# Three of the first six sums x + 0.01 tanh(x) moved from VectorE to TensorE, and late scalings put ahead of late statistics

**Profile.** The page is one execution under the profiler, slowest core; times in us unless marked ns, Lnnn a source line. Parts: engine busy times, 40 slices in busy tenths (PEclk is TensorE's granted clock), DMA queues, the critical chain, the costliest instruction groups (busy, mean ns, idle before and its releaser), DMA issues. The chain is left out here.

```text
span 1527.1 us, 63939 instructions
## 1 busy us (share of the span) xinstructions
PE 1485.9 (97%) x22603; PEld 1156.6 (76%) x22603; DVE 1392.0 (91%) x3311; ACT 1224.0 (80%) x2912; POOL 1331.1 (87%) x1305
## 2 busy tenths in 40 slices
PE   7899999999999999999999999999896999999998
PEld 7777777777777777777777777777785888888887
DVE  6699999999999999999999999999789999999998
ACT  3788888888888888888888888888346888788886
POOL 2499999999999999999999999999688888888887
PEclk9999999999999999999999999999887999999999
DMA  5300000000000000000000000001021000000001
GB/s 120 106 8 7 7 8 8 7 7 8 8 7 7 8 7 7 8 8 7 7 8 8 7 7 8 7 7 26 7 55 24 0 0 0 0 0 0 0 0 42
DMA packets 21721, 21.68 MB, mean 14 GB/s; under 512 B 12092, under 2 KB 19498, under 8 KB 21321
## 3 DMA queue, kind: packets, MB, share of 16 engines
q1 hardware_dynamic: 19852, 19.81, 4.8%
q0 software_dynamic: 800, 0.91, 0.2%
q10 hardware_dynamic: 1044, 0.64, 0.2%
HBM read 14.43 MB, written 6.92 MB: 14 GB/s over the span
## 5 line engine op out<-in xcount | busy, mean ns | idle before, releaser
L758 DVE SCALAR_TENSOR_TENSOR y<-ps,negb,abar 128x375 f32<-128x375 f32 x820 | 459.4, 602 | 22.0 <-PE ps L656 2.2
L634 PE MATMUL ps<-AThi,y0hi 64*128 64x150 f16 (+1 forms) x4920 | 446.5, 218 | 0.2 <-DVE y L758 0.2
L634 PE MATMUL ps<-ATlo,y0hi 64*128 64x150 f16 (+1 forms) x4920 | 446.6, 215 | 0.0
L634 PE MATMUL ps<-AThi,y0lo 64*128 64x150 f16 (+1 forms) x4920 | 446.3, 215 | 0.0
L710 POOL TENSOR_TENSOR y0lo<-y_whole,y0hi 128x384 f16<-128x384 f32 x410 | 375.2, 915 | 37.8 <-ACT y_whole L683 12.4
L724 POOL TENSOR_TENSOR y<-y 128x370 f32<-128x370 f32 x410 | 400.8, 977 | 1.0 <-DVE y L758 1.0
L1340 POOL TENSOR_TENSOR rs<-var,expo 128x8 f32<-128x8 f32 x180 | 314.1, 1755 | 48.2 <-DVE var L1407 48.2
L681 ACT ACTIVATE y0hi<-ps 128x384 f16<-128x384 f32 x410 | 219.1, 534 | 135.3 <-PE ps L616 135.3
L656 PE MATMUL ps<-z_whole,W1s 128*128 128x375 f32 x820 | 313.7, 504 | 0.0
L690 ACT ACTIVATE z_whole<-ps 128x375 f32<-128x375 f32 x615 | 294.8, 540 | 0.7 <-PE ps L634 0.6
L765 DVE TENSOR_REDUCE pooledT<-y 128x380 f32 (+1 forms) x410 | 223.1, 545 | 51.0 <-POOL y L724 50.8
(11 more groups left out here) (190 smaller groups left out, 2474.9 us busy)
## 6 DMA issues: line engine op xcount, KB each, us to landing
z_static<-z_rows SPq DMA_DIRECT2D x410, 18.0 KB
xs<-in_x_v SPq DMA_DIRECT2D x5, 720.7 KB, 9.1
z_rows<-zp SPq DMA_DIRECT2D x12, 240.0 KB
h_rows<-h SPq DMA_DIRECT2D x16, 96.0 KB, 1.8
h2r<-h_rows SPq DMA_DIRECT2D x6, 256.0 KB, 2.6
out<-h2r SPq DMA_DIRECT2D x6, 256.0 KB, 2.3
z_rows<-zp POOLq DMA_DIRECT2D x3, 240.0 KB, 2.9
h<-in_txt SPq DMA_DIRECT2D x1, 512.0 KB, 4.6
```

The source lines that it names most:

```text
L634: last = nc.tensor.matmul(ps[:, Z1B + 2 * p + j, f0 * V:f0 * V + w], y[rows, par, p, t * C:(t + 1) * C], a[rows, BAND0[t]:BAND0[t] + w], s ...
L758: nc.vector.scalar_tensor_tensor(y1[:, par, 2 * p + i].rearrange("p f v -> p (f v)"), ps[:, Y1B[p][i], 0:GV], negb1[:, 0:1], abar[:].rearr ...
```

**Timings so far.**

| what | before |
|---|---|
| time, median of 3 runs (lowest to highest) | 1528.01 us (1527.78 to 1529.67) |
| profiled execution: its own time / its span | 1528.88 us / 1527.1 us |
| busy share of the span: PE, DVE, ACT, POOL | 97%, 91%, 80%, 87% |
| opening of the last stage: first tanh to first tanh of the second pass | 1150.88 to 1166.58 us |
| share of the chain that ended last that lies on PE | 24% |

**Computes.**

```python
def step(h, _):
    h = h + 0.01 * jnp.tanh(h)
    h = h * jax.nn.sigmoid(h)
    h = _layernorm(h, ln_w, ln_b)
    h = jnp.einsum('bsc,dc->bsd', h, W) + b
    return (h, None)
x, _ = jax.lax.scan(step, x, None, length=N_ITERS)   # N_ITERS = 30
...
h = h + _L0_ffn_ref(_layernorm(h, axis=-1), ...)
```

**Patch.** For chunks 2, 3 and 4 of the first pass TensorE makes the sum in the chunk's PSUM bank: the identity times x (which starts the bank), then `pct` times tanh(x), added to it. VectorE's sum of these chunks is dropped, their SiLU reads the bank, and the semaphore of the sums is split in one per engine. On VectorE, at step 3, the scaling of chunk 4 is put ahead of the statistics and centring of chunk 5.

```diff
@@ -1257,7 +1257,7 @@
     x0_ready = sem("x0_ready")
     x_ready = sem("x_ready")
     th_done = sem("th_done")
-    y0_made = sem("y0_made")
+    y0_made = [sem("y0_made_by_vector"), sem("y0_made_by_tensor")]
     y_ready = [sem("y_ready_by_tensor"), sem("y_ready_by_vector")]
     g_done = sem("g_done")
     bn_done = sem("bn_done")
@@ -1289,6 +1289,16 @@
 
         return not isinstance(n, int) or n >= k
 
+    ON_TENSOR = (2, 3, 4)
+
+    def y0_wait(eng, n):
+
+        by_tensor = sum(1 for k in ON_TENSOR if k <= n)
+        if n in ON_TENSOR:
+            eng.wait_ge(y0_made[1], by_tensor)
+        else:
+            eng.wait_ge(y0_made[0], n + 1 - by_tensor)
+
     def squares(pairs, b):
         return pairs[:, b].rearrange("p j (i k) -> p (j i) k", i=2)[:, :, 2]
 
@@ -1353,18 +1363,18 @@
                 if late(s, CH + 2):
                     act.wait_ge(y_ready[c % 2], half(2) + 1)
                 elif late(s, 2):
-                    act.wait_ge(y0_made, s - 1)
+                    y0_wait(act, s - 2)
                 nc.scalar.activation(th[:, c % 2, :], x0[:, c, :] if opening(s) else ps[:, c, :],
                                      ACT.Tanh).then_inc(th_done, 1)
             if on(1):
                 n, cn = s - 1, (c - 1) % CH
                 if opening(n):
-                    act.wait_ge(y0_made, n + 1)
+                    y0_wait(act, n)
                 else:
                     act.wait_ge(y_ready[cn % 2], half(1) + 1)
                 if late(n, NG):
                     act.wait_ge(gn_done, n - NG + 1)
-                nc.scalar.activation(g_[:, cn % NG].rearrange("p r d -> p (r d)"), x0[:, cn, :] if opening(n) else ps[:, cn, :],
+                nc.scalar.activation(g_[:, cn % NG].rearrange("p r d -> p (r d)"), x0[:, cn, :] if opening(n) and n not in ON_TENSOR else ps[:, cn, :],
                                      ACT.Silu).then_inc(g_done, 1)
             if on(4):
                 n, b = s - 4, c % 2
@@ -1384,6 +1394,12 @@
                     last = nc.tensor.matmul(ps[:, cn, j * P:(j + 1) * P], gT[:, b, j * P:(j + 1) * P], wf,
                                             start=False, stop=(j == CP - 1), skip_group_check=True)
                 last.then_inc(x_ready, 1)
+            if on(0) and opening(s) and s in ON_TENSOR:
+                pe.wait_ge(x0_ready, s + 1)
+                nc.tensor.matmul(ps[:, c, :], ident[:], x0[:, c, :], start=True, stop=False, skip_group_check=True)
+                pe.wait_ge(th_done, s + 1)
+                nc.tensor.matmul(ps[:, c, :], pct[:], th[:, c % 2, :], start=False, stop=True,
+                                 skip_group_check=True).then_inc(y0_made[1], 1)
             if on(0) and c % 2 == 0 and not opening(s):
                 pe.wait_ge(th_done, s + 1)
                 nc.tensor.matmul(ps[:, c, :], pct[:], th[:, c % 2, :], start=False, stop=True,
@@ -1426,21 +1442,22 @@
 
     def vector(dve):
         def before(s):
+            if s in LATE_SCALE_AT:
+                c = EARLY + LATE_SCALE_AT.index(s)
+                dve.wait_ge(centred[1], c - EARLY + 1)
+                first_scale(dve, c)
             if s in LATE_STATS_AT:
                 c = EARLY + LATE_STATS_AT.index(s)
                 first_statistics(dve, c)
                 v_.tensor_tensor(x0[:, c, :].rearrange("p (r d) -> p r d", d=D), rows(c),
                                  spread(means(bs0, c), P, CR), ALU.subtract).then_inc(centred[1], 1)
-            if s in LATE_SCALE_AT:
-                c = EARLY + LATE_SCALE_AT.index(s)
-                dve.wait_ge(centred[1], c - EARLY + 1)
-                first_scale(dve, c)
 
         def body(s, c, on, half):
             if on(0) and opening(s):
-                dve.wait_ge(th_done, s + 1)
-                v_.scalar_tensor_tensor(x0[:, c, :], th[:, c % 2, :], 0.01, x0[:, c, :],
-                                        ALU.mult, ALU.add).then_inc(y0_made, 1)
+                if s not in ON_TENSOR:
+                    dve.wait_ge(th_done, s + 1)
+                    v_.scalar_tensor_tensor(x0[:, c, :], th[:, c % 2, :], 0.01, x0[:, c, :],
+                                            ALU.mult, ALU.add).then_inc(y0_made[0], 1)
             elif on(0) and c % 2 == 1:
                 dve.wait_ge(th_done, s + 1)
                 v_.scalar_tensor_tensor(ps[:, c, :], th[:, c % 2, :], 0.01, ps[:, c, :],
```

**Effect.** Change in run time: -0.16%.

The changed kernel took 1527.26 us (median of 13 runs, 1526.79 to 1529.94); the kernel before, timed beside it again, 1529.67 us (13 runs, 1527.78 to 1532.65). The ratio is 0.9984 with a 95% interval of 0.9977 to 0.9991: 2.4 us faster, at least 1.4 and at most 3.5. The profiled executions show the other order, 1529.26 us after against 1528.88 us before, so what was won cannot be read from two spans; it has to be read inside the last stage.

The account below looks back on a forecast made before the run. TensorE's gapless run from the last stage's loop on was taken as fixed, with VectorE pacing the opening ahead of it. VectorE's saving, set against the added products and TensorE's clock, gave a gain of about 1.1 us: 1526.9 us, between 1525.4 and 1528.6.

Parts of the forecast that it names:

- VectorE sets the pace of the opening: Last stage's opening, ahead of its loop: TensorE idles 10.43 us until VectorE's first scaled chunk; ScalarE waits 3.07 us for VectorE.
- The first transposes come 1.2 us earlier: Opening, TensorE: first transposes at 1159.9 instead of 1161.10, as two of three dropped additions are ahead of them.
- The third transposes come about 1.5 us earlier: Opening, TensorE: third transposes, waiting for VectorE at 1166.89, start about 1.5 us earlier as far as VectorE goes.
- Tanh of chunk 4 starts 2.6 us earlier: Opening, ScalarE: scaling chunk 4 ahead of the late statistics starts its tanh some 2.6 us earlier, giving TensorE work sooner.
- The added products fall into idle time, apart from the pair of chunk 4, which costs 2 to 4 us: Opening, TensorE: products of chunks 2 and 3 fill idle time; chunk 4's pair, between first and second transposes, costs 2 to 4 us.
- the term for VectorE's saving: Opening, VectorE: three additions of 0.69 us dropped, 2.1 us in all, part kept by the wait for the last chunk's transfer.
- the case that the pair of chunk 4 runs at half clock and holds up the third transposes: Opening, TensorE: without an earlier full clock the third transposes start near 1166.5 or later; with it, near 1165.4.
- the prediction's way to a slower kernel: Half clock through chunk 4's pair, second transposes and first projection: third transposes after 1167.5, kernel 1528.8 us; no separate chance given.

**Why the prediction was right or wrong.**

The prediction was 1526.9 us, between 1525.4 and 1528.6; 1527.26 us were measured. It forecast a gain of 1.1 us from a time before of 1528.01 us (3 runs); measured were 2.4 us (1.4 to 3.5) from 1529.67 us (13 runs). So the direction held and the gain was sized too small. That the time itself came within 0.4 us is partly luck: the time before was taken 1.7 us too low and the gain 1.3 us too small, and the two offset each other.

In what follows the landing is the moment at which VectorE can start the statistics of chunk 5, whose transfer lands last; the third scaled chunk is the VectorE multiplication that TensorE's third group of transposes waits for.

- *VectorE sets the pace of the opening.* Held, and this is the main cause: VectorE has three operations of 0.60 us fewer between the landing and the third scaled chunk, 6.79 us in place of 8.60. With VectorE's three sums left out altogether, the new order, and TensorE idle and at half clock as before, this stretch was 6.79 us too and the kernel had the whole gain: 0.9985 of the time before, against 0.9984 for the change. With products added to TensorE and VectorE as before the stretch stayed at 8.60 us and the ratio was 0.9997.
- *The first transposes come 1.2 us earlier.* By the landing they come 1.21 us earlier (3.55 us after it before, 2.34 after); by the first tanh only 0.83, as the last chunk landed 0.38 us later in the profiled execution. The number is right in part by luck: the prediction put it down to the sums of chunks 2 and 3, but what left this stretch is the sum of chunk 3 and the scaling of chunk 4. With the sums moved and the old order kept, the first transposes came 2.94 us after the landing, only 0.61 us earlier.
- *The third transposes come about 1.5 us earlier.* 1.43 by the first tanh (16.01 and 14.58 us): 1.81 us by the landing, less the 0.38 us by which it came later. So this agreement, too, is partly luck.
- *Tanh of chunk 4 starts 2.6 us earlier.* 2.33 by the first tanh (8.99 and 6.66 us after it), 2.71 by the landing.
- *The added products fall into idle time, apart from the pair of chunk 4, which costs 2 to 4 us.* Those of chunks 2 and 3 are recorded with 1.91 to 2.07 us each at half clock (1.76 for the last, during which the clock rose), and TensorE waits for VectorE after them. The pair of chunk 4, recorded with 1.02 us each at the full clock, took 1.72 us from its start to the second transposes. It is not on the path: the third transposes waited 1.27 us for VectorE after it. Two products of one size start 1.71 us apart at half clock and 0.87 at full. The Trainium skill, "TensorE: Matmul & The Clock Gate", section "Wait — 56ns, not 53.3ns?", gives the spacing of back-to-back matmuls as their columns over the clock at 1.2 GHz, and as that plus about 2.5 ns at 2.4 GHz. The trace agrees as to the ratio, 1.97.
- *The step that failed is the size of the gain, in the term for VectorE's saving.* It was put at 1.5 us, as three sums of 0.69 us less what the wait for the landing keeps. Operations of 0.69 us start 0.60 us apart, and the sum of chunk 2, ahead of the landing, brings nothing by itself: with the sums moved and the old order kept, VectorE's wait there grew from 0.42 to 1.15 us and the queue behind shrank by 1.21 us, two operations. The third 0.60 us is the scaling of chunk 4, moved into the room that this sum left; the prediction credited that move only with an earlier tanh. Together they are 1.81 us.
- *From 1.5 us the prediction came down to 1.1, for the case that the pair of chunk 4 runs at half clock and holds up the third transposes.* In the changed kernel's profiled execution this did not occur: the granted clock was 1.00 from 1161.76 to 1164.76 us, while the pair ran. It did occur with the sums moved and the old order kept. There the pair ran at half clock, TensorE came last, and the third transposes started 1.00 us after the third scaled chunk in place of 0.74: a cost of 0.26 us. By the second transposes the clock was full again in that run (they are recorded with 0.60 us, against 1.11 at half clock before). What half clock through these and the first projection as well would cost, the prediction's way to a slower kernel, no run with the pair shows.

What stays open: 1.81 us are seen on the path, and 2.4 measured. The interval begins at 1.4, so the 0.6 us between them need no further cause, but the runs don't exclude one. In a second set of runs the kernel with VectorE's three sums left out took 1527.27 us against 1529.32 for the kernel before (31 runs), 2.05 us less.

**What to carry to other kernels.**

Count a queue from the last event that it must wait for, here the landing of the last chunk: work taken out ahead of that event only becomes waiting, until something from behind it is moved into the hole. Neither half of this change shows its worth alone for this reason: the new order with all sums left on VectorE brought 0.18 us at the last tanh of the trace and no gain in time (1.0005), and the moved sums in the old order lost one of three operations to the wait. And an operation in a full queue is worth the distance to the next start (0.60 us), not its recorded duration (0.69).

**What was not expected of the hardware.**

- The last stage began between 1150.18 and 1153.36 us in the six traces, with the same program ahead of it: a spread of 3.2 us, more than the gain. The landing of the last chunk moved too, by when the granted clock fell during attention's last products: they took 1.16 us before, where the clock fell part way, and 1.54 after, at half clock, and the landing came 0.38 us later. They took 1.54 us as well in the kernel with VectorE's sums left out and no product added, so the added products are not the reason. VectorE's distance from there to the third scaled chunk repeated to 0.01 us where its queue was the same (8.60 twice, 6.79 twice).
- The granted clock fell back in the profiled executions of two of the three kernels with products added. With VectorE's sums kept, it stood at 0.94 of full, then at 0.50 for 3 us after an idle 2.14 us of TensorE, although TensorE was busy again; with the sums moved and the old order kept, it fell from 1.00 to 0.50 after an idle 2.34 us. With the change itself, where that gap was 0.98 us, it stayed at 1.00. In the first of these the third transposes still waited 0.19 us for VectorE; in the second TensorE came last, at a cost of 0.26 us.
- TensorE's busy time says little of the stage's speed. In the first 18 us of the stage it was busy 6.36 us before and 14.62 after, and the stage got faster. In the loop a product recorded with 1.02 us is followed by the next one's start after 0.86. The Trainium skill, "Trainium Kernel Development and Optimization", section "Performance Expectations", calls matmul busy time a bad metric for how close a kernel is to roofline, as matmuls are pipelined; the 0.86 us beside the 1.02 agrees with that.
